# Hybrid transformer layer on one core: rows normalized on ScalarE, x turned in fp32, the scales on GpSimd, one cast in four on VectorE

### What does this kernel compute?

```python
x = x + causal_attention_with_rope(layernorm(x))   # 16 heads of 64, 4 key/value heads
x = x + moe(layernorm(x))      # 8 experts, hidden 512, the top 2 by softmax gates, exact gelu
x = x + full_attention(layernorm(x))               # 16 heads of 64, no mask
x = x + moe(layernorm(x))      # the same expert weights

def layernorm(x):              # over the last axis, eps = 1e-5
    return (x - mean(x)) / sqrt(var(x) + eps)
```

### Which lines change?

The rows are normalized by ScalarE, as an activation with a scale (1/deviation) and a shift (minus mean over deviation) for each row, ahead of attention and ahead of the experts. Mean and variance come from one aggregation per tile on VectorE, and scale and shift from three operations on GpSimd; the square root on ScalarE and the reciprocal on VectorE are gone. x is turned in fp32, and is split into halves as it leaves PSUM: ScalarE rounds it, VectorE subtracts. The homes of the routed rows are written by GpSimd. In the second attention VectorE casts one unit in four, where it was two in four. The orders of all four engines are written anew.

```diff
@@ -102,26 +102,27 @@
 def first_attention():
-    pe = ("S V0 X|m00 M1 S m01 X|TX S X m02 P0|Y0 m03 S m10 X|S Y1 X P1|m11 m12 S X m13|rT S X|P2 S X m20 M0|"
-          "S X|S X W0 m21|m22 W1 W2 W3 S rP X m23|S rG P3 X|m30 S X|S m31 P4 X|S X|S m32 m33 X")
-    act = "E U0 N1|E|E K0|E|rH H0 E K1|E|E|E|E N0|E|E|H1 E|E|E XH|E|E H2"
-    dve = ("m00 Z0 D R|R XK|m01 m02 R|R C0|m03 m10 D R m11|C1 R|m12 m13 rK R|C2 m20 R rC|D rD R m21|"
-           "m22 WA R rE LX ST|rF R|m23 C3 R|D m30 rS R|rA R m31 rB|R C4 m32|m33 R rN XL")
-    pool = "L2 R|R|R|R rL|L0 R rY rX|R|R rY rY|rX R|R|R|R L1|R|R|rV R rX|R rR|rV R"
+    pe = ("S V0 m00 X M1|S m01 TX m02 X P0|S Y0 X|S X|m03 S m10 Y1 P1 m11 m12 X|m13 S X|S m20 X P2 M0|S X|"
+          "m21 S m22 X|S W0 W1 rT W2 X|W3 S m23 X rG|m30 rP P3 S X|S m31 X|S X P4|S X|S X m32 m33")
+    act = "E U0 N1|XH E|E|K0 rH E H0|K1 E|E|E|E|N0 E H1|E|E|E|E|LX E|E|E H2 rN"
+    dve = ("m00 rC D R|Z0 R|XL R m01 m02|R C0 m03|m10 m11 D R|m12 C1 R m13|rD m20 R|C2 R m21|m22 rK D WA R|"
+           "m23 rA R ST rE m30 C3|rS R|R rF|D R rB m31|C4 R|R|m32 R m33")
+    pool = "L2 R|R rY|R|rL rX R|L0 R|R rY|R|R|R L1|R rY|R|R|R|rV rR rX R|R|R rV rX"
     return Attention("a", True, True, 1, 5, 1, pe, act, dve, pool, ("L2",), (), ())
 def second_attention():
-    pe = ("S m00 V0 M1 X m01|S X m02|S X|V1 S m03 X Y0 m10|S X|rT TX S X m11|P0 S X|m12 Y1 m13 S X|"
-          "rG P1 S X rP|S X W0 m20 W1 W2|S m21 M0 W3 X|S X m22 P2|m23 S X|m30 S X m31|S m32 X|P3 S X m33")
-    act = "E U0 N1|rH E|E U1|E|K0 E|E H0|E XH|K1 E H1|E|E|N0 E|E|E H2|E|E H3|E"
-    dve = ("m00 D R Z0 rC|m01 R m02|LX R m03 rD|R Z1|D XK rK R m10|m11 R|L0 m12 R XL|m13 R|rA D L1 R|"
-           "rE rF m20 rB R|m21 R WA ST m22|R|D m23 R m30|L2 R m31|rS m32 R|L3 m33 R rN")
-    pool = "R|R rL|R|R|R rX|R|R|R rY|R|rY R|rV R|R|rY R|R|rR rV rX R|R rX"
-    return Attention("b", False, False, GROUP, 4, 2, pe, act, dve, pool, (), (1, 3), ())
+    pe = ("m00 S X V0 M1 m01|S X|m02 S X Y0|S V1 X m03 TX m10|rT S X m11|S X Y1 P0 m12|S X|rG m13 S m20 X rP|"
+          "P1 m21 S X|S m22 X M0|W0 S W1 X|W2 W3 S m23 X|S P2 X|m30 S X|m31 S m32 X|P3 S m33 X")
+    act = "rH E U0|N1 E|E|K0 E U1 XH|E|E|K1 H0 E|E|H1 E|E N0|E|E LX|E H2|E rN|E|H3 E"
+    dve = ("m00 rC Z0 D R m01|m02 R|R m03 Z1 XL|rK R|m10 D R rD|m11 m12 R L0|R m13|m20 rA R|D m21 R rE|L1 rF R|"
+           "rB R m22|R WA m23|ST D R|R m30 rS L2 m31|m32 R L3|m33 R")
+    pool = "R rL|R|R|R|R|R|rX R|rY R|R rY|R|R|rY R|R|rR R|rV R rX|R rV rX"
+    return Attention("b", False, False, GROUP, 4, 2, pe, act, dve, pool, (), (1,), ())
 class RouteSignals:
...
@@ -251,11 +252,9 @@
 def pe_turn_x(pe, m, s, b):
-    wait(pe, s.ln_low, b + 1)
-    for part in range(2):
-        for t in range(NT):
-            last = pe.transpose(m.tr16[:, (part * NT + t) * P:(part * NT + t + 1) * P],
-                                m.xn16[:, t, part, :], m.ident16[:, :])
+    wait(pe, s.ln_done, b + 1)
+    for t in range(NT):
+        last = pe.transpose(m.tr32[:, t * P:(t + 1) * P], m.xn[:, t, :], m.ident32[:, :])
     last.then_inc(s.x_turned, 1)
...
@@ -490,10 +489,24 @@
     act.activation(m.rows[0:2, p, :], m.tr32[0:2, :], ACT.Copy).then_inc(s.max_kept, 1)
-def act_ln_high(act, m, s, b):
-    wait(act, s.ln_done, b + 1)
+def act_rows(act, m, rows, b):
+    for t in range(NT):
+        n = b * NT + t
+        last = act.activation(rows[:, t, :], m.x[:, n * D:(n + 1) * D], ACT.Identity, bias=m.shift[:, n:n + 1],
+                              scale=m.rstd[:, n:n + 1])
+    return last
+def act_ln(act, m, s, b):
     wait(act, s.x_turned, b)
-    act.activation(m.xn16[:, :, 0, :], m.xn[:, :, :], ACT.Copy).then_inc(s.ln_high, 1)
+    act_rows(act, m, m.xn, b).then_inc(s.ln_done, 1)
+def act_x_high(act, m, s, b):
+    wait(act, s.x_turned, b + 1)
+    act.activation(m.xt[:, 0, :], m.tr32[:, :], ACT.Copy).then_inc(s.x_high, 1)
 def act_keep_y(act, m, s, before, p):
...
@@ -514,8 +527,12 @@
                 act_keep_y(act, m, s, st.previous(), int(task[1]))
             elif task == "rH" and main and st.g == 1 and st.b:
                 route_high(act, m, s, st.b - 1)
-            elif task == "XH" and main and st.g == 1 and not st.is_last_batch():
-                act_ln_high(act, m, s, st.b + 1)
+            elif task == "LX" and main and st.g == 1 and not st.is_last_batch():
+                act_ln(act, m, s, st.b + 1)
+            elif task == "XH" and main and st.g == 2 and not st.is_last_batch():
+                act_x_high(act, m, s, st.b + 1)
+            elif task == "rN" and main and st.g == 0 and st.b:
+                route_rows_normed(act, m, s, st.b - 1)
             elif task[0] == "U" and prep:
                 act_values_high(act, m, a, s, n, int(task[1]))
             elif task[0] == "H":
...
@@ -534,11 +551,13 @@
 def attention_act(act, m, a, s):
-    act_ln_high(act, m, s, 0)
+    act_ln(act, m, s, 0)
+    act_x_high(act, m, s, 0)
     def ends(last):
         for p in range(2):
             act_keep_y(act, m, s, last, p)
+        route_rows_normed(act, m, s, B - 1)
         route_high(act, m, s, B - 1)
     every_step(act, lambda st, **k: act_step(act, m, a, s, st, **k), ends)
...
@@ -547,24 +566,27 @@
-def dve_ln(dve, m, s, b):
-    wait(dve, s.ln_low, b)
-    for t in range(NT):
-        last = dve.tensor_scalar(m.xn[:, t, :], m.x[:, bass.ds(b * (NT * D) + t * D, D)],
-                                 m.mean[:, bass.ds(b * NT + t, 1)], m.rstd[:, bass.ds(b * NT + t, 1)],
-                                 ALU.subtract, ALU.mult)
-    last.then_inc(s.ln_done, 1)
-def dve_ln_low(dve, m, s, b):
-    wait(dve, s.ln_high, b + 1)
-    dve.tensor_tensor(m.xn16[:, :, 1, :], m.xn[:, :, :], m.xn16[:, :, 0, :], ALU.subtract).then_inc(s.ln_low, 1)
-def dve_keep_x(dve, m, s, b):
-    wait(dve, s.x_turned, b + 1)
-    dve.tensor_copy(m.xt[:, :, :], m.tr16[:, :].rearrange("p (x q) -> p x q", x=2)).then_inc(s.x_kept, 1)
+def dve_x_low(dve, m, s, b):
+    wait(dve, s.x_high, b + 1)
+    dve.tensor_tensor(m.xt[:, 1, :], m.tr32[:, :], m.xt[:, 0, :], ALU.subtract).then_inc(s.x_kept, 1)
+def dve_moments(dve, m, tiles):
+    for n in range(tiles.start, tiles.stop):
+        last = dve.bn_aggr(m.moments[:, n, :], m.bn[:, n * BN:(n + 1) * BN])
+    return last
+def pool_scale(pool, m, tiles, done, before):
+    rstd, mean, var = m.rstd[:, tiles], m.moments[:, tiles, 0], m.moments[:, tiles, 1]
+    pool.tensor_scalar(m.shift[:, tiles], mean, -1.0, None, ALU.mult)
+    pool.tensor_scalar(rstd, var, EPS, None, ALU.add).then_inc(done, 1)
+    wait(pool, done, before + 1)
+    pool.tensor_tensor(rstd, rstd, m.power[:, 0:tiles.stop - tiles.start], ALU.pow).then_inc(done, 1)
+    wait(pool, done, before + 2)
+    pool.tensor_tensor(m.shift[:, tiles], m.shift[:, tiles], rstd, ALU.mult).then_inc(done, 1)
 def dve_stats(dve, m, b):
...
@@ -682,17 +704,13 @@
                 dve_stats(dve, m, st.b - 1).then_inc(s.stats, 1)
             elif task[0] == "r" and main and st.b and st.g == ROUTE_STEP[task]:
                 route_dve(dve, m, s, st.b - 1, task)
-            elif task == "LX" and main and st.g == 1 and not st.is_last_batch():
-                dve_ln(dve, m, s, st.b + 1)
-            elif task == "XL" and main and st.g == 1 and not st.is_last_batch():
-                dve_ln_low(dve, m, s, st.b + 1)
-            elif task == "XK" and main and st.g == 2 and not st.is_last_batch():
-                dve_keep_x(dve, m, s, st.b + 1)
+            elif task == "XL" and main and st.g == 2 and not st.is_last_batch():
+                dve_x_low(dve, m, s, st.b + 1)
             elif task[0] == "Z" and prep:
                 dve_values_low(dve, m, a, s, n, int(task[1]))
             elif task[0] == "C" and queries:
                 dve_rope(dve, m, a, s, n2, int(task[1]))
-            elif task[0] == "L" and task != "LX" and queries:
+            elif task[0] == "L" and queries:
                 dve_split_low(dve, m, a, s, n2, int(task[1]))
             elif task[0] == "m" and prep:
                 dve_max(dve, m, a, s, n, task)
...
@@ -701,9 +719,7 @@
 def attention_dve(dve, m, a, s):
     dve.sem_inc(s.x_added, 1)
     dve.tensor_copy(m.free[:, :], m.region[:, :]).then_inc(s.r.linked, 1)
-    dve_ln(dve, m, s, 0)
-    dve_ln_low(dve, m, s, 0)
-    dve_keep_x(dve, m, s, 0)
+    dve_x_low(dve, m, s, 0)
     def ends(last):
         dve_norm(dve, m, s, last, GROUP - 1)
...
@@ -940,13 +956,22 @@
 def route_scale(pool, m, s, b):
-    wait(pool, s.r.linked, linked_before(s, b, "rN"))
-    tiles = slice(b * NT, (b + 1) * NT)
-    pool.tensor_tensor(m.rstd[:, tiles], m.var[:, tiles], m.power[:, :], ALU.pow).then_inc(s.r.scaled, 1)
+    wait(pool, s.r.seen, s.routed + b + 1)
+    pool_scale(pool, m, slice(b * NT, (b + 1) * NT), s.r.scaled, 3 * (s.routed + b))
+def route_rows_normed(act, m, s, b):
+    wait(act, s.r.scaled, 3 * (s.routed + b + 1))
+    wait(act, s.r.low, s.routed + b)
+    act_rows(act, m, m.xr, b).then_inc(s.r.normed, 1)
 def route_low(pool, m, s, b):
```

(77 more changed lines are left out.)

### What does the profiler show before the change?

How to read it: one execution, slowest core, us unless ns; L and a number is a source line. 1 busy time by engine, 2 the same in 40 slices (tenths; PEclk the granted TensorE clock), 3 DMA queues, 4 the chain that set the end, 5 groups by cost and what they waited for, 6 DMA issues and landing times.

```text
span 2079.0 us, 57278 instructions
## 1 busy us (share of the span) xinstructions
PE 1720.0 (83%) x20832; PEld 1218.7 (59%) x20832; DVE 1688.5 (81%) x3744; ACT 1324.2 (64%) x2884; POOL 1424.1 (68%) x1469
## 2 busy tenths in 40 slices
PE   0898889888988887497399999999999999983893
PEld 0466666666666665496156656565656565653793
DVE  5787887979787873587798898989898989894686
ACT  3586766667676754496178676767676767671793
POOL 1586868787777865367078687878777777784473
PEclk9999999999999998799599999999999999997897
DMA  5221212122221220332333232322222322212234
GB/s 220 58 49 48 57 46 54 45 57 52 50 54 47 61 50 19 79 95 91 90 76 73 56 76 56 77 59 73 64 71 61 77 64 70 70 40 46 79 96 150
DMA packets 164034, 143.26 MB, mean 69 GB/s; under 512 B 23664, under 2 KB 157040, under 8 KB 163248
## 3 DMA queue, kind: packets, MB, share of 16 engines
q1 hardware_dynamic: 154672, 120.92, 22.8%
q0 software_dynamic: 9088, 18.70, 2.6%
HBM read 30.12 MB, written 23.15 MB: 26 GB/s over the span
## 4 chain that ended last, share of the span: by engine, by line
PE 41%; DVE 35%; POOL 9%; issue 6%; DMA 3%; ACT 3%; SPq 2%; DVEq 0%; POOLq 0%; ACTq 0%
DVE maxes L661 10%; PE pj L378 6%; POOL pl L600 5%; DVE ph L588 4%; PE mx L274 4%; PE st L332 3%; PE st L333 3%; PE pv L1245 3%; PE pj L232 2%; PE pv L356 2%; PE pv L359 2%; PE pv L361 2%; DVE y L612 2%; DVE xn L554 2%; POOL slots_in L967 2%
## 5 line engine op out<-in xcount | busy, mean ns | idle before, releaser
L600 POOL TENSOR_TENSOR pl<-pf,ph 128x512 f16<-128x512 f32 (+3 forms) x1024 | 984.4, 980 | 358.8 <-ACT ph L460 203.9
L458 ACT ACTIVATE pf<-st 128x512 f32<-128x512 f32 (+3 forms) x1024 | 526.5, 516 | 247.9 <-PE st L336 153.4
L661 DVE TENSOR_REDUCE maxes<-mx 128x1 f16<-128x512 f32 (+3 forms) x1024 | 574.1, 582 | 96.7 <-PE mx L277 58.8
L356 PE MATMUL pv<-vb,ph 128*128 128x66 f16 x3328 | 412.7, 194 | 18.1 <-POOL pl L600 16.7
L359 PE MATMUL pv<-vb,ph 128*128 128x64 f16 x3328 | 411.2, 194 | 0.0
L361 PE MATMUL pv<-vb,pl 128*128 128x66 f16 x3328 | 409.4, 193 | 0.0
L274 PE MATMUL mx<-kt,turned 128*128 128x512 f16 (+3 forms) x1024 | 341.9, 344 | 78.8 <-DVE maxes L661 77.5
L356 PEld LDWEIGHTS pv<-vb,ph 128*128 128x128 f16 x3328 | 313.6, 97 | 126.4 <-POOL pl L600 52.6
L460 ACT ACTIVATE ph<-st 128x512 f16<-128x512 f32 (+3 forms) x768 | 376.4, 490 | 0.0
L332 PE MATMUL st<-turned,kt 128*128 128x512 f16 (+3 forms) x1024 | 351.2, 343 | 12.9 <-DMA turned<-rows 11.5
L333 PE MATMUL st<-turned,kt 65*128 65x512 f16 (+3 forms) x1024 | 353.1, 345 | 0.0
(11 more groups left out here) (210 smaller groups left out, 3862.6 us busy)
## 6 DMA issues: line engine op xcount, KB each, us to landing
turned<-eh SPq DMA_DIRECT2D x256, 128.0 KB, 2.4
kt<-eh SPq DMA_DIRECT2D x320, 64.0 KB
turned<-el SPq DMA_DIRECT2D x256, 64.0 KB, 2.0
kt<-el SPq DMA_DIRECT2D x160, 64.0 KB
send<-slots_in SPq DMA_DIRECT2D x78, 129.0 KB
yt<-returned SPq DMA_DIRECT2D x32, 256.0 KB, 3.5
send<-send SPq DMA_DIRECT2D x16, 256.0 KB, 2.6
returned<-ob,to POOLq DMA_INDIRECT x156
```

Of the source, the lines that this page charges most:

```text
L356: pe.matmul(m.pv[:, h % 2, qt, :], m.ph[:, r, q], v[:, kc, hv, 0:VW], start=first, stop=False, skip_group_check=True)
L458: last = act.activation(m.pf[:, r, q0:T], m.st[:, u % 2, q0:T], ACT.Exp, scale=HD ** -0.5)
L600: eng.tensor_tensor(m.pl[:, r, q0:T], m.pf[:, r, q0:T], m.ph[:, r, q0:T], ALU.subtract)\
L661: dve.tensor_reduce(m.maxes[:, h // 2, qt, h % 2:h % 2 + 1], m.mx[:, k % 2, 0:(qt + 1) * P if a.causal else T], AX.X, ALU.max).then_inc(s. ...
```

### How fast was the old version?

| | |
|---|---|
| median of three | 2080.74 us (2078.62 to 2081.72) |
| the profiled execution | 2081.04 us, span 2079.0 us |
| busy share of the span | PE 83%, DVE 81%, POOL 68%, ACT 64% |
| chain that ended last | PE 41%, DVE 35%, POOL 9%, issue 6%, DMA 3%, ACT 3% |
| start of the output projection of five successive batches, second attention | 1258.78, 1366.33, 1473.90, 1581.50, 1689.10 us |
| the same, first attention | 264.92, 360.20, 454.12, 547.82, 642.30 us |

### Did it help?

Run time went down by 3.2%.

The kernel took 2014.56 us after the change (median of four, 2012.58 to 2016.53), where it had taken 2081.23 us in runs on the same chip. The ratio is 0.9677, with a 95% interval of 0.9656 to 0.9698. The profiled execution took 2016.53 us, its span 2014.8 us.

What follows compares the result with a forecast made beforehand. The prediction took VectorE and TensorE to bind the second attention together, the gain there bounded by TensorE's gaps, 37 us in 500. Its terms: 2080.7 - 48 - 16 + 12 - 2 = about 2027 us, range 1988 to 2062.

Steps and rivals of the forecast that it cites:

- The second attention: Second attention: half of VectorE's casts go to ScalarE; some 6 us of a 107.6 us batch return, about 48 us over eight.
- the cast would no longer queue behind a row maximum: Second attention: with half the casts on ScalarE, the cast stops queuing behind a row maximum; no separate size.
- The first attention: First attention: VectorE loses 5.3 us a batch and more, only partly on the path; 2 us a batch, 16 us gained.
- GpSimd's added operations: GpSimd, 16 batches: three short operations and the homes; a quarter of some 3 us a batch delays subtractions, costing 12 us.
- The way to a loss that the prediction named: Both attentions: ScalarE and GpSimd stall for scales, 16 batches pay 3 us each; about 2129 us; chance of slower 0.09.
- The starts: Starts of the two attentions: each loses a square root and some links, about 1 us gained each.

### Why was the prediction right in its time, and where a step was off?

The prediction said 2027 us, from 1988 to 2062, faster with a chance of 0.87. The kernel took 2014.56 us.

**The cause.** VectorE was relieved of work that stood in its queue ahead of the row maxima and casts for which TensorE and GpSimd wait. TensorE's matmuls of the maxima waited 77.5 us for VectorE in the whole span before the change and 5.4 us after it. In the second attention the casts are enough: handing one unit in four from VectorE to ScalarE, with nothing else changed, took the kernel from 2076.87 to 2043.36 us, and the second attention from 745.6 to 716.0 us; with those casts put back into the finished kernel the second attention took 741.8 us where it had taken 705.7. In the first attention it is the row normalizations: put back on VectorE in the finished kernel, they made it 22 us longer with the four tiles of a batch in a row and 29 us longer with the tiles one at a time, of 41.6 us gained. But that gain needs the new orders too: all the new work in the old orders left the first attention at 656.2 us, and the old work in the new orders brought it to 641.3. In the finished kernel the rows count in the second attention as well. Back on VectorE in bursts of four they made it 35.6 us longer and took the whole kernel to 2082.35 us, and one tile at a time 10.8 us longer. So the worth of casts and rows doesn't add up to the gain; either one, put back, can take nearly all of it there.

**The second attention: right in size, with two flaws.** The prediction took six us a batch off 107.6, bounded by TensorE's gaps, and 48 us over eight batches. A batch takes 101.1 us now, 6.5 less, and TensorE's gaps fell from 33.6 to 11.6 us in four batches. It gave the cast as the reason, which the kernels with the casts alone moved and alone put back bear out. It said that the cast would no longer queue behind a row maximum; for the casts that VectorE keeps this isn't so. GpSimd waited 76.2 us for 128 of them before and 38.6 us for 64 after, 0.6 us for each at both times. And it gave the rows no part in this attention.

**The first attention: the term was too small.** The prediction counted VectorE's relief of 5.3 us a batch and some more, and said that "only part of it is on the path: I count 2 us a batch, 16 us". A batch went from 94.4 to 88.2 us, and the attention gave 41.6 us, 10.2 of them in TensorE's own busy time (578.80 to 568.63 us, its granted clock from 0.96 to 0.99). The mechanism was right. The size was taken from VectorE's busy share (83%), as though an engine with idle time could hold others up only in part. With all the new work in the old orders VectorE was busy 75% of the time and not a microsecond came back; in the new orders the row operations alone, 5.7 us of a batch, are worth 3 to 4 us of it. How much of the relief is on the path is set by where in a step it falls, which a share of busy time doesn't show.

**GpSimd's added operations: the term fell.** The prediction set 12 us against the gain, for three operations and the homes in each of 16 batches at up to the 1.04 us of the power that was already there. The added ones take some 200 to 254 ns, about 0.9 us a batch in all, and GpSimd was as busy as before (294.18 us in four batches of the first attention, from 292.16) while its subtractions waited less (48.8 us, from 68.4). No experiment took these operations away by themselves, so that their cost on the path is zero isn't shown.

**The way to a loss that the prediction named is real in the old orders.** It was that ScalarE, which executes in order, stalls for the scales with the exponentials behind it. In the finished kernel ScalarE waits 0.0 us for them in the first attention and 11.8 us in the second. With the same work in the old orders it waits 14.0 us in the first attention, and there TensorE's wait for ScalarE's exponentials rose from 0.6 to 22.1 us while its wait for VectorE's maxima fell from 29.2 to 5.6 us. The one took what the other gave.

**The starts: the wrong sign.** The prediction counted a gain of 2 us for a square root and some links. The stretches ahead of the two attentions grew by 6.7 and 7.7 us. The cause is read from the trace: the power of 32 columns takes 5.46 us on GpSimd, and with the steps around it x is ready to be normalized at 51.4 us and not at 44.4. The first output projection came at 172.7 us or later in all five kernels that were run with this power, and at 167.8 or earlier in the three without it. No experiment put the square root back by itself.

The sum came out some 12 us too high, 10 by the profiles. Against its terms, the first attention brought 26 us more and the 12 us held back for GpSimd weren't seen; the starts took 16 us more, the second attention brought 8 us less between its first and last projection than the 48 counted over eight whole batches, and the stretch after it took 3, which other kernels with the same work there don't show. That the total came so near is in part luck: errors of 38 us to one side and 27 to the other largely cancel.

**What stays open.** The trace tells where the first attention's gain goes in the old orders, but no kernel moved the normalizations to another place among these orders, which might do better. What TensorE's lower clock adds to a stretch, and whether it follows from the waits, wasn't separated. Of the first attention's 41.6 us the rows explain 22 to 29; the rest is the new orders, the turn in fp32, the split out of PSUM and the shorter moments together, and none of the last three was tried alone.

### What carries over to other kernels?

When two engines bind together, hand work to the third that idles, and hand it from the engine whose waits feed the others; bound the gain by the gaps of the engine that stays. Moving work in a software pipeline and setting its order can be one change: here all the moved work in the old orders brought 10 us, the new orders on the old work 1 us, and both together 67 us. Some moves need no new order: half of the casts alone, in the old orders, brought 33.5 us. So try a move by itself, and where it brings nothing look for the wait that took the old one's place before you judge it. A burst of four small operations on an engine with short turns can cost more than the same four spread out: 24.8 us over the second attention, though nothing in the first. A one-time step on a slow engine at the head of a phase can be paid in full, as the 7 us were here.

### What did the runs show of the hardware?

The same VectorE operation can take three times as long and more beside GpSimd. Four row tiles of 128x128 in fp32 take 1.11 us together at 44.38 us, when GpSimd has nothing to do, and the shortest single one 332 ns; a single one takes 1002 ns on average in the midst of the first attention, where GpSimd executes subtractions of up to 1160 ns. Of the 64 tiles of x in the kernel before, the 23 that no GpSimd instruction overlaps take 336 ns on average, and each of the 41 others, which take 706 to 1203 ns, ends 82 to 87 ns after a GpSimd instruction ends. On 128x4 the effect is bare. Two operations of one shape, one after the other, in the second attention of the kernel before (1258.8 to 1689.1 us, lines):

```profile
L1007 DVE TENSOR_TENSOR half<-bn 128x4 f32<-128x4 f32 x4 | 4.6, 1142 | 0.0
...
L1008 DVE TENSOR_TENSOR var<-bn 128x4 f32<-128x4 f32 x4 | 0.6, 151 | 0.0
```

The first of the chain takes 1142 ns, close to the length of one GpSimd subtraction (1164 ns), which begins some 50 ns before it in each of the four batches, and the next 151 ns. The time stands as busy time of VectorE and not as a wait, so a profile read by busy shares shows VectorE fuller than its own work makes it. The Trainium skill says in "SBUF — State Buffer", section "SBUF: two separate sides", that VectorE and GpSimd share a pair of ports, that a VectorE operation needs it in a mode that uses two ports or with two inputs in SBUF, and that whoever starts first holds it for a whole instruction while "the other fully blocks"; ScalarE's ports never wait. This case's traces agree: the same row tile on ScalarE took 477 to 513 ns in every one of 128 cases of the kernel after, beside the same subtractions.

The casts that stay on VectorE got longer, 847 ns on average after the change where they had been 685 over four batches, though there are half as many. The shortest take 407 and 408 ns in both kernels.

GpSimd's power goes by columns: 1.04 us for 4 of them and 5.46 us for 32, where a multiplication takes 0.20 and 0.25 us.
